# Causal mask of the self-attention: selects on the probabilities on GpSimd, in place of mask matmuls on the scores

## The diff under test

The mask table `hide_kq` and the matmul that adds it are gone. After each exponential of the self scores, GpSimd waits for it and for its own previous select, runs a one-element add, and sets to zero the probabilities of later keys in the diagonal blocks of the step (one block of 128 columns in two of five steps, two such blocks in the other three). The sums wait for the selects in place of the exponentials.

```diff
@@ -39
-MADE, PADS = 27, 6
+MADE, PADS = 25, 6
@@ -316,6 +315,7 @@
         max_out, max_in = C_("maxima_stored", 16), C_("maxima_placed", 16)
         used = {"s": C_("self_probs_used", H), "x": C_("cross_probs_used", 2 * NXU, 1)}
         o_taken = {"s": C_("self_sums_taken", H // HEADS_UP), "x": C_("cross_sums_taken", XH // 2)}
+        hidden = C_("later_keys_hidden", NSU)
         tiles_added = C_("cross_probs_added", NADD, 1)
         kb_ready = C_("key_bias_ready", 1)
         sq_ready = C_("key_squares_made", C)
@@ -418,7 +418,7 @@
             nc.gpsimd.memset(ln_x[:], 0.0).then_inc(made, 1)
             nc.gpsimd.memset(nmax_pad[:], 0.0).then_inc(made, 1)
             zero_in = [(ident, ALU.not_equal, 1.0, 0.0, -1), (identb, ALU.not_equal, 1.0, 0.0, -1),
-                       (hide_kq, ALU.is_ge, NEG, 0.0, 1), (hide_qk, ALU.is_ge, NEG, 0.0, -1),
+                       (hide_qk, ALU.is_ge, NEG, 0.0, -1),
                        (before, ALU.is_gt, 0.0, 1.0, 1)]
             for m, _, _, base, _ in zero_in:
                 nc.gpsimd.memset(m[:], base).then_inc(made, 1)
@@ -502,6 +502,23 @@
                         two = lambda x: x[:].rearrange("p (j h) -> p j h", h=XH)[:, :, 2 * ch:2 * ch + 2]
                         nc.gpsimd.tensor_tensor(two(k_inv), two(k_ss), two(minus_half), ALU.pow
                                                 ).then_inc(k_powered.sem, 1)
+                    elif name == "s_scores":
+
+                        pool.wait_ge(s_done.sem, s_done.at(sec, SCORED[sec.kind][name, i]))
+                        if i or sec.kind == BOTH:
+                            pool.wait_ge(hidden.sem, hidden.of(sec.s, i))
+                        nc.gpsimd.tensor_tensor(tick[:, 10:11], ones[0:1, 0:1], ones[0:1, 0:1], ALU.add)
+                        u = i % 5
+                        tile = pr_s[:, i % NPS, :]
+                        if u == 4:
+                            blocks = tile.rearrange("p (b q) -> p b q", b=2)[:, :, 0:P]
+                        elif u % 2 == 0:
+                            blocks = tile[:, 0:P]
+                        else:
+                            blocks = tile.rearrange("p (b q) -> p b q", b=T)[:, 0:T:3, :]
+                        two = [[0, 2]] if u % 2 or u == 4 else []
+                        nc.gpsimd.affine_select(out=blocks, in_=blocks, compare_op=ALU.is_ge, fill=0.0, base=0,
+                                                pattern=two + [[1, P]], channel_multiplier=-1).then_inc(hidden.sem, 1)
                     elif name == "r_norm":
                         power("r")
                     elif name == "r_places":
@@ -672,9 +689,8 @@
                 def scored(dst, h, k):
 
                     w = S - k * P
-                    mm(dst[:, 0:w], ks[0:MAXROW + 1, h, k * P:(k + 1) * P], qs[0:MAXROW + 1, h, k * P:S],
-                       start=True, stop=False)
-                    return mm(dst[:, 0:P], identb[:], hide_kq[:], start=False, stop=True)
+                    return mm(dst[:, 0:w], ks[0:MAXROW + 1, h, k * P:(k + 1) * P], qs[0:MAXROW + 1, h, k * P:S],
+                              start=True, stop=True)
 
                 for name, i in sec.steps:
 
@@ -724,7 +740,7 @@
                             pe.wait_ge(o_taken["s"].sem, o_taken["s"].of(sec.s, i))
                         else:
                             whole("s_v", 0)
-                        pe.wait_ge(s_done.sem, s_done.at(sec, SCORED[sec.kind]["s_scores", 10 * i + 9]))
+                        pe.wait_ge(hidden.sem, hidden.of(sec.s, 10 * i + 10))
                         for k in range(T):
                             for row in range(HEADS_UP):
```

More of the change, by code:

```diff
@@ L210, in attention_and_routing @@
         identb = sb("identb", [P, P], BF16)
-        hide_kq = sb("hide_kq", [P, P], BF16)
         hide_qk = sb("hide_qk", [P, P], BF16)
@@ L431, in _ @@
                 nc.gpsimd.memset(rank[:, :, e], float(E - e)).then_inc(made, 1)
-            pool.wait_ge(made, 14 + E)
+            pool.wait_ge(made, 13 + E)
             for m, op, fill, _, sign in zero_in:
```

## The program it belongs to

```python
def heads(w, b):
    return (x @ w + b).reshape(bs, seq, H, HS).transpose(0, 2, 1, 3)
q = heads(Wq, bq)
k = heads(Wk, bk)
v = heads(Wv, bv)
scores = jnp.einsum('bhqd,bhkd->bhqk', q, k) / SCALE
causal_mask = jnp.arange(seq)[None, :] > jnp.arange(seq)[:, None]
scores = jnp.where(causal_mask, jnp.float32(-1000000000000.0), scores)
probs = jax.nn.softmax(scores, axis=-1)
attn = jnp.einsum('bhqk,bhkd->bhqd', probs, v)
```

## The kernel as it stood

| | before |
|---|---|
| measured, median of 3 | 2339.6 us (2332.35 to 2340.39) |
| profiled execution, its own time | 2336.78 us |
| its span | 2335.0 us |
| mean granted TensorE clock | 0.915 |
| TensorE matmul busy | 1990.7 us (85%) |
| VectorE busy | 1125.5 us (48%) |
| ScalarE busy | 778.3 us (33%) |
| GpSimd busy | 382.2 us (16%) |
| mask matmul on the scores, L677 | 512, 96.2 us busy, mean 222 ns |
| exponential of the self scores, L568 | 320, 171.3 us busy; 195.1 us idle before them, for L677 |

### Its profile

How to read it: one execution, slowest core, us unless ns; L and a number is a source line. 1 busy time by engine, 2 the same in 40 slices (tenths; PEclk the granted TensorE clock), 3 DMA queues, 4 the chain that set the end, 5 groups by cost and what they waited for, 6 DMA issues and landing times. The chain is left out here.

```text
span 2335.0 us, 30153 instructions
## 1 busy us (share of the span) xinstructions
PE 1990.7 (85%) x10098; PEld 1115.6 (48%) x10098; DVE 1125.5 (48%) x2344; ACT 778.3 (33%) x1210; POOL 382.2 (16%) x387
## 2 busy tenths in 40 slices
PE   3679998999899899989998999899899489999910
PEld 2246335534553563356335534553562357767710
DVE  6615854684467448545854684466435301001012
ACT  0033352345244424523352345235336031231200
POOL 1004002300330032024002300330130100000056
PEclk9589998999899999989998999899999689999965
DMA  7405101500150034005101600150000033214035
GB/s 226 44 1 99 14 1 58 82 1 10 58 73 2 17 80 44 1 29 98 15 1 58 82 1 10 53 67 2 13 4 1 13 104 131 86 44 148 13 114 169
DMA packets 112388, 120.82 MB, mean 52 GB/s; under 512 B 9584, under 2 KB 106577, under 8 KB 112248
## 3 DMA queue, kind: packets, MB, share of 16 engines
q1 hardware_dynamic: 87232, 86.87, 18.5%
q10 hardware_dynamic: 18880, 17.48, 2.3%
q0 software_dynamic: 6144, 14.67, 2.0%
HBM read 79.04 MB, written 42.07 MB: 52 GB/s over the span
## 5 line engine op out<-in xcount | busy, mean ns | idle before, releaser
L584 ACT ACTIVATE pr_x<-psum,key_bias,k_inv 128x512 f32<-128x512 f32 x416 | 299.4, 775 | 351.2 <-PE psum L790 340.1
L1058 DVE TENSOR_TENSOR xn_x<-xn_x,pr_x 128x1024 f32<-128x1024 f32 x240 | 292.9, 1220 | 70.2 <-ACT pr_x L584 67.7
L790 PE MATMUL psum<-qT,xk 64*128 64x512 f32 x1088 | 318.5, 654 | 3.0 <-ACT pr_x L584 1.9
L801 PE MATMUL psum<-pr_x,xv 128*64 128x512 f32 x1088 | 298.3, 628 | 0.0
L935 DVE TENSOR_REDUCE nmax<-psum 128x1 f32<-128x512 f32 (+3 forms) x512 | 221.5, 485 | 71.8 <-PE psum L670 70.0
L568 ACT ACTIVATE pr_s<-psum 128x512 f32<-128x512 f32 x320 | 171.3, 608 | 195.2 <-PE psum L677 195.1
L1302 DVE TENSOR_TENSOR oe<-psum,b 128x512 f32<-128x512 f32 x24 | 16.6, 692 | 314.2 <-PE psum L1277 314.2
L1265 PE MATMUL psum<-xeT,w 128*128 128x384 f32 x512 | 167.2, 489 | 0.0
L1277 PE MATMUL psum<-w,hT 128*128 128x256 f32 x768 | 166.4, 379 | 0.0
L669 PE MATMUL psum<-k_stack,q_stack 96*128 96x512 bf16 (+3 forms) x512 | 137.4, 329 | 29.4 <-DMA k_stack<-parts 13.1
L461 POOL TENSOR_TENSOR inv_r<-var_r,minus_half 128x4 f32<-128x4 f32 x8 | 8.1, 1007 | 916.9 <-DVE var_r L911 916.9
(11 more groups left out here) (210 smaller groups left out, 2721.5 us busy)
## 6 DMA issues: line engine op xcount, KB each, us to landing
w<-in_L_ffn_w SPq DMA_DIRECT2D x16, 1024.0 KB, 6.7
parts<-pr_s SPq DMA_DIRECT2D x48, 256.0 KB, 2.1
q_stack<-parts SPq DMA_DIRECT2D x48, 256.0 KB, 9.0
k_stack<-parts SPq DMA_DIRECT2D x48, 256.0 KB, 19.3
cb<-in_ctx SPq DMA_DIRECT2D x8, 1152.0 KB
expert_in<-xn_x ACTq DMA_DIRECT2D x12, 512.0 KB, 9.2
xe<-expert_in SPq DMA_DIRECT2D x8, 768.0 KB, 6.4
expert_out<-oe ACTq DMA_DIRECT2D x8, 768.0 KB, 3.7
```

The costliest lines, as they stand in the source:

```text
L584: nc.scalar.activation(pr_x[:, (2 * i + hh) % NPX, :], SX(k - 2 + hh), ACT.Exp, bias=bias, scale=k_inv[:, j * XH + h:j * XH + h + 1]).then ...
L790: mm(dst, xk[lo:lo + XD, hp, j * P:(j + 1) * P], qT[lo:lo + XD, hp, :], start=True, stop=True, tile_position=(lo, 0)).then_inc(s_ready.sem, 1)
L801: mm(O["x"][lo:lo + XD, :], xv[:, j, 2 * hp + hh, :], pr_x[:, (2 * i + hh) % NPX, :], start=j == 0, stop=j == KT - 1, tile_position=(0, lo ...
L1058: V.tensor_tensor(added, both_heads(i - 1) if j == 1 else added, both_heads(i), ALU.add).then_inc(tiles_added.sem, 1)
```

## Measured

The kernel now needs 1.9% more time.

The changed kernel takes 2380.97 us (median of 4 runs, 2372.03 to 2387.83) against 2337.1 us (median of 4): slower by some 44 us, the ratio is 1.0187 with a 95% interval of 1.0146 to 1.0229. The profiled execution of the changed kernel is the longest of its four; the other three have a mean clock of 0.893 to 0.899.

The account below looks back on a forecast made before the run. The prediction took TensorE to set the pace in the cross stage and ScalarE in the self-only stretches. Selects adding 37 us, less 21 us for removed mask matmuls, gave +16 us: 2355 us, range 2332 to 2378.

Parts of the forecast that it names:

- The removed mask matmuls: Cross stage, TensorE: 1.9 us saved per turn, with the float32 weight loads about 3 us, some 21 us over 7 turns.
- the saved matmuls: Self-only stretches: ScalarE is the pace, so mask matmuls removed there are worth nearly nothing.
- a burst to end 2.5 us later: Self-only stretches: GpSimd's 0.7 us per step against ScalarE's 0.5 makes a burst of eight end about 2.5 us later.
- The first section: Its four groups of self scores: each burst ends later because of the selects, 10 us added.
- The third group: One self-only group in each of 7 turns, with the router's inverse queued behind it on GpSimd: 17 us added.
- the waits in the cross stage: Cross stage: each group's sums wait about 0.7 us for the last select, 14 times, 10 us added.
- the last group of a turn: Last self-only group of a turn: its later burst hides behind the router's matmuls; no cost counted.
- the two terms: Whole kernel: 37 us added by the selects and 21 us saved by the removed mask matmuls, together +16 us.
- Contention of the selects with VectorE: GpSimd's selects against VectorE's additions: a further cost, named without a size.
- The way to the other side: GpSimd at ScalarE's pace, cross-stage waits covered: 8 us added, 21 to 25 saved, 2324 us; faster by over 0.5%: 0.19.

## Afterwards

### Why the prediction was wrong

The forecast was 16 us slower, 2355 us, with an upper end of 2378; measured were 44 us slower, 2381 us. The direction was right and the size was not.

The 44 us are 27 us that the selects cost, less 11 us that the removed matmuls gave back, and 28 us that the forecast missed. The main cause of these 28 is TensorE's clock, on top of a wait that was foreseen. With the selects in and the mask matmuls kept as well, the kernel took 2365.2 us against 2338.4 us, with the mean clock unchanged (0.916 against 0.915): 27 us are the price of the selects at an unchanged sum of half-clock time. With the mask matmuls alone taken out and no selects, it took 2327.7 us, 11 us less. The two together should give 16 us more; the changed kernel has 44 us more, and its mean clock is 0.892 in the profiled execution, about 515 us at 1.2 GHz where 397 us were. The remaining 28 us belong to neither part alone; by the intervals of the three ratios they are uncertain by about 12 us.

That the clock is in them, and that TensorE's idleness in the self-only stretch brings it down, is shown by filling: with forty useless matmuls in the wait of the third group, and the selects just as late, the kernel took 2366.1 us, 15 us less than the changed kernel. In the profile the 32 matmuls of the sums went from 4.50 us back to 2.36 us and a turn from 225.3 us to 218.5 us. The mask matmuls put back in the self-only steps alone gave 2362.2 us, 19 us less. So 15 to 19 us are shown to be this; the other 9 to 13 weren't separated.

Point by point:

- The removed mask matmuls were to be worth some 21 us. Mis-sized: 11 us. The term rested on a gap of 0.15 us between the mask matmul and a float32 matmul, taken as what would be saved. The gap stayed: from the score matmul to the float32 one 0.38 us became 0.32, so each was worth 0.06 us, and 32 in each of 7 cross stages are 13 us.
- In the self-only stretches the saved matmuls were to be worth nearly nothing. Wrong in sign beside the selects. There they gave more than they cost, for they kept TensorE active; putting them back, in those steps alone, took the changed kernel from 2381.0 to 2362.2 us. Even without selects their loss lowered the clock: with the mask matmuls alone taken out, the third group's sums took 3.8 to 4.5 us in place of 2.36.
- GpSimd was to need 0.7 us a step against ScalarE's 0.5, and a burst to end 2.5 us later. The lateness was nearly right, 2.1 us: the third group's sums started 6.21 us after the start of the burst in place of 4.08. The reason was right in part. A step took 0.50 us (one block) or 0.62 us (two) there, and 1 us of the 2.1 was the router's inverse, ahead of the last select. The selects themselves took 0.28 and 0.40 us.
- The first section was to lose 10 us. It lost 9.9 us in the profile, with some luck: the waits of its four groups grew by 7.9 us, and the rest came by the clock, which the sum did not have.
- The third group was to cost 17 us over seven turns, the waits in the cross stage 10 us. The third group's sums started 2.1 us later a turn, 15 us in all. In the cross stage the waits were 1.54 and 0.15 us in place of 0.73 and nothing, some 1 us a turn where 1.4 us were foreseen. All waits of the sums grew by 30.2 us (20.9 to 51.1), where the forecast had 37; with the mask matmuls kept the waits grew by 26.5 us and the kernel was 27 us slower.
- That the last group of a turn hides behind the router's matmuls was right for the wait, which stayed at nothing; its sums took 4.5 us, against 4.4 in most turns before.
- So 27 - 11 = 16 meets the forecast by luck: the two terms were too large by 10 us each, which cancels. The step that failed is the one that is not in the sum: it priced TensorE's work after a longer wait at the durations of the trace before. Those had been taken at a granted clock of 1.00 in the stretch of the sums, and after the change it was 0.75 there and 0.51 in the next, where it had been 0.65.
- Contention of the selects with VectorE, named as a cost that couldn't be priced, was there and small. The additions took 1227 ns in the mean against 1220, but 1.34 us where a select ran beside them; and a small add of GpSimd that fell beside an addition took 0.74 to 1.09 us in place of 0.18, 42 times. The last small add before each group of sums took 0.18 us.
- The way to the other side, GpSimd at ScalarE's pace, failed on the small add and the wait between selects: 0.50 and 0.62 us a step, and 0.57 and 0.68 us in the first section, against ScalarE's 0.49.

What stays open: with the same selects writing to an unused buffer and no sums waiting for them, the kernel still took 2349.3 us, 11 us more than before. The router's inverse then comes late (VectorE waits 3.2 us for it, 1.1 before), later exponentials wait up to 4.1 us in all for the selects, and the mean clock is 0.912; these weren't told apart. So it isn't known how the 27 us divide between waits of the sums and the router. And the 28 us are by difference of medians whose runs spread over 8 to 16 us.

### What to carry to other kernels

Price a longer wait of TensorE twice: by its length, and by what the work behind it costs at half the clock. Where a stretch is already paced by another engine, cheap matmuls in it may not be waste: here, beside the selects, putting them back there made the kernel 19 us faster. When a mask moves to GpSimd, the place to try is where TensorE sets the pace (with selects in the cross stage only, the median was 2329.9 us, with runs on both sides of the old time), and look at what else queues on that engine, here the router's inverse.

### What the runs showed of the hardware

- A kernel can be made faster by matmuls that nobody reads: 2381.0 to 2366.1 us with forty in each of seven turns.
- A VectorE addition of two SBUF tensors and a GpSimd instruction held each other up: one-element adds on GpSimd took 0.74 to 1.09 us beside such an addition and 0.18 us otherwise, and the addition 1.34 us beside a select and 1.22 us otherwise.
- The length of a turn came out mostly at few values although the work differed: 218.2 to 218.8 us in five turns of the kernel before and 218.3 to 218.5 us in four turns with the fillers, 221.7 to 222.1 us in four with all mask matmuls put back, 225.1 to 225.3 us in five after the change. Some turns lie elsewhere, such as one of 214.0 us with the mask matmuls taken out. So a small change in a turn may not show, or may cost more than its own length.
- One kernel can vary from run to run by more than the whole effect of the change: with selects in the cross stage only, runs took from 2310.8 us at a mean clock of 0.925 to 2358.2 us at 0.901. Why its clock varies was not found.
